# Attention steps reordered: scores in rows of two units, all other work at two places

## What was changed

The function that lists a step is rewritten. Units 0 and 1 of both kinds of scores now follow each other, then come piece 0 of `weigh`, `normalise`, `max_turn` and the first half of the extras; then units 2 and 3, then pieces 1, 2 and 3 of `weigh` and the second half of the extras; then unit 4 and `weigh_copy`. No instruction is added or removed; all engines follow the new list.

```diff
--- before.py
+++ after.py
@@ -1379,20 +1379,27 @@
 
 
 def attention_step(L, s, extras):
-    base = []
+
+    out = []
     for u in range(len(COUPLES)):
-        base.append(("scores_k", L, s, u))
+        out.append(("scores_k", L, s, u))
         if s + LEAD < STEPS:
-            base.append(("scores_q", L, s + LEAD, u))
-        if u == 2 and s + LEAD - 1 < STEPS:
-            base.append(("max_turn", L, s + LEAD - 1))
-        if s and u < NI:
-            base.append(("weigh", L, s - 1, u))
-        if s > 1 and u == 1:
-            base.append(("normalise", L, s - 2))
+            out.append(("scores_q", L, s + LEAD, u))
+        if u == 1:
+            if s:
+                out.append(("weigh", L, s - 1, 0))
+            if s > 1:
+                out.append(("normalise", L, s - 2))
+            if s + LEAD - 1 < STEPS:
+                out.append(("max_turn", L, s + LEAD - 1))
+            out += extras[:len(extras) // 2]
+        if u == 3:
+            if s:
+                out += [("weigh", L, s - 1, j) for j in range(1, NI)]
+            out += extras[len(extras) // 2:]
         if s and u == 4:
-            base.append(("weigh_copy", L, s - 1))
-    return with_extras(base, extras)
+            out.append(("weigh_copy", L, s - 1))
+    return out
 
 
 def first_scores(L):
```

## The computation

```python
h = _layernorm(x) * (1 + ca) + sa
x = x + ga * attn(h)           # the part below
h = _layernorm(x) * (1 + cb) + sb
x = x + gb * ffn(h)            # experts: top 2 of 8, block 1 with a capacity

# attn, the same in both blocks once q, k, v are made
scores = jnp.einsum('bhqd,bhkd->bhqk', q, k) / jnp.sqrt(jnp.float32(HEAD_DIM))
scores = jnp.where(causal[None, None], scores, -jnp.inf)
attn = jax.nn.softmax(scores, axis=-1)
out = jnp.einsum('bhqk,bhkd->bhqd', attn, v)
```

## The kernel as it stood

| what | value |
|---|---|
| median of 3 runs | 680.87 us (676.62 to 681.14) |
| profiled execution: its own time | 680.83 us |
| its span in the trace | 678.9 us, mean granted TensorE clock 0.868 of full speed |
| TensorE matmul busy | 559.5 us (82%) |
| VectorE busy | 421.4 us (62%) |
| ScalarE busy | 315.7 us (47%) |
| GpSimd busy | 158.8 us (23%) |
| 150 to 200 us: TensorE, VectorE, ScalarE busy | 45.05, 41.59, 31.31 us; clock 0.94 |
| 440 to 500 us: TensorE, VectorE, ScalarE busy | 53.80, 51.47, 37.47 us; clock 0.94 |
| chain that ended last | TensorE 51%, VectorE 19%, issue 8% |

### One profiled run, no edit

The page is one execution under the profiler, slowest core; times in us unless marked ns, Lnnn a source line. Parts: engine busy times, 40 slices in busy tenths (PEclk is TensorE's granted clock), DMA queues, the critical chain, the costliest instruction groups (busy, mean ns, idle before and its releaser), DMA issues.

```text
span 678.9 us, 14663 instructions
## 1 busy us (share of the span) xinstructions
PE 559.5 (82%) x5781; PEld 350.5 (52%) x5781; DVE 421.4 (62%) x1187; ACT 315.7 (47%) x618; POOL 158.8 (23%) x227
## 2 busy tenths in 40 slices
PE   3785899879888779999999878899798888669970
PEld 2443445445444346767666554445454444358860
DVE  4779698887978222553557587987987812333323
ACT  1211576645656633435342445775554646036530
POOL 5004212130120100000010112312152240416771
PEclk9655699989989879999999996998988986759975
DMA  7464872212100000001424215133120010050216
GB/s 207 110 177 123 224 226 83 84 47 77 30 4 4 2 1 1 1 0 41 123 68 114 64 48 151 52 107 85 34 66 4 8 38 1 15 146 26 52 29 192
DMA packets 56747, 48.61 MB, mean 72 GB/s; under 512 B 6952, under 2 KB 53595, under 8 KB 56668
## 3 DMA queue, kind: packets, MB, share of 16 engines
q1 hardware_dynamic: 51560, 44.44, 23.1%
q0 software_dynamic: 5120, 3.24, 1.9%
HBM read 27.48 MB, written 21.14 MB: 72 GB/s over the span
## 4 chain that ended last, share of the span: by engine, by line
PE 51%; DVE 19%; issue 8%; POOL 4%; ACT 4%; DMA 2%; POOLq 0%; DVEq 0%; ACTq 0%; SPq 0%
PE pvb L800 9%; PE bank L875 8%; PE pair L884 8%; PE bank L776 5%; DVE negmax L1115 3%; PE pair L747 3%; DVE negmax L1113 3%; ACT pw L523 2%; DVE negmax L1109 2%; PE pair L810 2%; POOL token_rows L406 2%; PE bank L782 2%; POOL slot_rows L394 2%; PE pair L838 1%; PE pair L826 1%
## 5 line engine op out<-in xcount | busy, mean ns | idle before, releaser
L523 ACT ACTIVATE pw<-bank 128x512 f32<-128x512 f32 x320 | 173.8, 597 | 110.6 <-PE bank L782 110.1
L800 PE MATMUL pvb<-pw,vaug 128*32 128x512 f32 (+3 forms) x1024 | 106.1, 494 | 7.6 <-ACT oT L545 7.2
L747 PE MATMUL pair<-kop,qop 55*128 55x384 bf16 (+3 forms) x512 | 75.4, 326 | 19.6 <-DVE negmax L1117 10.2
L776 PE MATMUL bank<-qop,kop 55*128 55x384 bf16 (+3 forms) x512 | 74.5, 323 | 20.6 <-ACT pw L523 19.5
L1113 DVE TENSOR_REDUCE negmax<-pair 128x2 f32<-128x1024 f32 x64 | 78.0, 1219 | 5.9 <-PE pair L753 4.9
L561 ACT ACTIVATE pw<-bank,rest 128x512 f32<-128x512 f32 x64 | 43.6, 686 | 70.9 <-PE bank L875 70.7
L1285 DVE SCALAR_TENSOR_TENSOR routed<-pair,gate,routed 128x128 f32<-128x128 f32 x128 | 36.0, 344 | 61.8 <-PE pair L884 61.8
L1115 DVE TENSOR_REDUCE negmax<-pair 128x2 f32<-128x768 f32 x64 | 61.0, 954 | 18.4 <-PE pair L753 18.3
L884 PEld LDWEIGHTS pair<-w,pw 128*128 128x128 f32 x512 | 62.1, 192 | 15.6 <-issue 13.4
L776 PEld LDWEIGHTS bank<-qop,kop 55*128 55x128 bf16 x512 | 26.7, 96 | 81.4 <-issue 45.8
L884 PE MATMUL pair<-w,pw 128*128 128x128 f32 x512 | 62.4, 275 | 0.7 <-DVE negmax L1117 0.7
(11 more groups left out here) (180 smaller groups left out, 835.8 us busy)
## 6 DMA issues: line engine op xcount, KB each, us to landing
qop<-scr_q SPq DMA_DIRECT2D x64, 102.0 KB
scr_q<-parts SPq DMA_DIRECT2D x48, 128.0 KB, 2.6
scr_k<-parts SPq DMA_DIRECT2D x48, 128.0 KB, 2.4
kop<-scr_k SPq DMA_DIRECT2D x64, 96.0 KB
token_rows<-blank SPq DMA_DIRECT2D x1, 2048.0 KB, 14.4
w<-in_L_ffn_W SPq DMA_DIRECT2D x8, 256.0 KB, 4.9
pw<-in_L_ffn_W SPq DMA_DIRECT2D x8, 256.0 KB, 5.3
kop<-token_rows SPq DMA_DIRECT2D x4, 512.0 KB, 5.5
```

Source lines behind the costliest of these rows:

```text
L523: nc.scalar.activation(pw[:, (s % 2) * ST_UNITS + 2 * k + v,:], src[:], ACT.Exp, scale=SCALE)\
L747: mm(u[:, v, c0:c0 + n], qop[rows, b % 2, 2 * g + pr, i * P:(i + 1) * P], kop[rows, b % 2, 2 * g + pr, 0:n], start=True, stop=False)
L776: mm(dst[v][:, c0:c0 + n], kop[rows, b % 2, 2 * g + pr, j * P:(j + 1) * P], qop[rows, b % 2, 2 * g + pr, j * P:T], start=True, stop=False)
L800: last = mm(pvb[32 * h:32 * h + 32, j * P:T], vaug[:, b * NI + j, col:col + 32], pw[:, (s % 2) * ST_UNITS + slot, c0:c0 + T - j * P], star ...
```

## Measured

The kernel now needs 11.4% more time.

The changed kernel takes 760.39 us (median of 4 runs, 751.03 to 762.88) against 681.0 us before (676.62 to 684.39): 1.114 times as long, interval 1.108 to 1.120. Slower was forecast, but at 687 us; the time lies far above the range of 670 to 704 us.

The account below looks back on a forecast made before the run. It took attention steps to be held by TensorE and VectorE in turn. Half of 14 us gains (7 us) against two fifths of 32 us costs (13 us) gave net 6 us slower: 687 us, range 670 to 704.

Parts of the forecast that it names:

- The direction and the cost that it named: Whole kernel: slower by net 6 us, with TensorE waiting where dependent work of other batches now stands next to each other.
- the term for the extras standing together: Transpose of h and the logits reading it, now adjacent: 0.9 us empty at some 14 pairs, 13 us before weighting.
- The factor of two fifths: Share of the 32 us of costs counted on the path, as VectorE has reductions queued meanwhile: 13 us lost.
- had priced them at 19: Second score unit of each row waits for a bank an exponential frees: 0.3 us, twice a step, 32 steps.
- the 7 us that the prediction counted: Half of the 14 us of gains in TensorE's product with the values, taken as on the path.
- The gains: Product with the values: 7 us from fewer piece boundaries, some 6.5 us from piece 0's wait for the accumulator copy.
- the 6.5 us counted: Piece 0 after two score units no longer waits for ScalarE's accumulator copy: 3.2 us this layer, some 6.5 in both.
- The rival: VectorE's backlog of two reductions covers every new TensorE stall, leaving only 14 us of gains: 667 us; faster by over 1%: 0.22.

## Afterwards

### Why the prediction was wrong

**The main cause of the 79 us** is that the layer norms, projections, splits and routing of other batches (the extras) now stand in two bunches a step instead of one at a time between the units of scores. Consecutive extras need each other across engines and every engine works through its list in order, so a hand-over stalls an engine, with the attention's own work behind it. With the new order kept and the extras spread again the kernel took 693.3 us instead of 760.4; with the old order kept and only the extras bunched it took 728.7 instead of 681.6. The new order alone costs 12 us, the bunches alone 47, and 20 us come only with both. What such a stall looks like: three pieces of the product with the values run ahead of the key projection, VectorE waits 2.53 us for that projection, and ScalarE 6.07 us for VectorE. A part of the 20 us can be seen too. The new order puts `max_turn`, in which GpSimd waits for its own store to land, ahead of the first bunch. At the start of the first block GpSimd waited 5.47 us there, and TensorE 6.57 us in the end, where it had waited 0.29; with the bunches ahead of `max_turn` and of the products with the values it waited 1.64.

**The direction and the cost that it named were right.** The prediction said that work of other batches is no longer spread and that TensorE waits at such pairs. The waits it named grew: logits for the transposed h from 1.3 us in 2 places to 6.7 in 7, projection for its transposed input from 1.6 in 2 to 6.2 in 8. That is 10.0 us more in 11 more places, against 13 us at 14 pairs.

**The step that failed** is the term for the extras standing together: "that 0.9 us is empty, at some 14 such pairs: 13 us", of which two fifths, some 5 us, were counted. It should have been 47 us (with the old order) to 67 (with the new). It went wrong in four ways:
- It priced pairs of TensorE products alone. The long chains are those of the first block's projections: TensorE, three operations on VectorE, then a split on ScalarE. In one step ScalarE sat idle 6.07 us. Spreading the extras in just the first nine steps, which hold these chains, took 39 us off.
- It left out what stands behind a waiting extra. ScalarE's exponentials of unit 4 stood behind such a split; putting them ahead of it on ScalarE alone, at 11 places, took 17 us off. Placing the bunches ahead of the products with the values and of `max_turn` took 24 us off, and both together only 17, so they seem to reach the same part of the loss; the 50 us that then remain over the spread list are not tied to one wait.
- It left out GpSimd, which takes part in the norms and the splits, and the store that it waits for in `max_turn`: the longest single wait of TensorE for a free bank, 6.57 us, came from there.
- It left out the clock. TensorE's busy time rose from 559.5 to 589.0 us with the same matmuls, at a mean granted clock of 0.805 instead of 0.868 (0.95 to 0.81 in the first block's attention). It was not changed by itself in any run, so how much of the 79 us is due to the clock stays open; 29.5 us is the busy time that it added, not all of it on the path.

**The factor of two fifths** rested on VectorE having reductions queued meanwhile. It was too low even for short waits. With the extras spread, TensorE's waits for a free bank rose by 29.3 us (19.5 to 48.8), where the prediction had priced them at 19, and the time by 12 after the gains. If the gains are the 7 us that the prediction counted, 19 of the 29 us were on the path, two thirds; that is an estimate. In a step without extras nearly all of it was: the bank waits grew by 1.0 us, TensorE was busy 0.34 us less, and the step took 0.4 us longer. With the bunches VectorE ran out of queued work: it waited 64.8 us for the transposes of `normalise` (L810), before 34.4.

**The gains** were of about the right size and were outweighed. The last three pieces of the product together hold TensorE 1.44 us where three apart are 1.68 by the rows of before. The wait for the copy of the accumulator fell from 7.2 to 4.9 us (3.3 with the extras spread), less than the 6.5 us counted. In a step without extras the waits for a free bank, 0.6 us before and 1.6 after, cost more than both: such a step takes 8.66 us instead of 8.2 to 8.3.

**The rival** that VectorE's backlog covers every new stall (667 us) fell with it.

### What to carry to other kernels

Where all engines follow one list in order, put independent work between two stages that need each other on different engines; count every hand-over of a bunch, and what stands behind it on the engine that waits, not only the pairs on the busiest engine. Look for stages in which an engine waits for a DMA, as GpSimd does here for its store, and keep side work that passes through this engine ahead of them. Price a change of order in three kinds of steps (without side work, with short chains, with long chains) rather than by one factor: here they lost 0.4 us, up to 3.7 in the second block, and up to 9.3 us each (18.7 us from one first piece of the product with the values to the next instead of 9.4).

Neither the sum of waits in the profile nor the longest of them is a measure of a loss. TensorE's waits for exponentials were 48.8 us (longest 1.7) where the time rose by 12 us with the extras spread, 32.1 us where it rose by 47 with only the extras bunched, and 52.8 us (longest again 1.7) where it rose by 36 with the extras spread in the first nine steps alone.

### What the runs showed of the hardware

With the same matmuls and more pauses between them TensorE was granted less clock, and a stage whose list no edit touched paid too. One product of the same shape in the changed kernel:

```profile
156.13 1.07 PE L800 MATMUL pvb<-pw,vaug 128*32 128x512 f32 x8
...
172.21 1.94 PE L800 MATMUL pvb<-pw,vaug 128*32 128x512 f32 x8
```

The first ran at full clock (1.00 granted from 155.0 to 160.2 us, the level of 2.4 GHz). From 166.0 to 174.0 us, where TensorE was busy 5.31 of 8 us, the mean was 0.58, most of it at 1.2 GHz. The Trainium skill (TensorE: Matmul & The Clock Gate, What's actually happening) says that the clock is set by how busy the engine has been recently, at half or full rate; the trace agrees, with 1.94 against 1.07 us, and with TensorE busy only 6.25 of the 10.6 us from 149.6 to 160.2 us, before the clock fell. Behind the last attention step, where no list differs, the stretch to the end took 107.7 us at 0.66 instead of 102.0 at 0.76, with TensorE busy 77.43 instead of 67.76 us. What made the clock lower there was not tested.
